# Causal mask: from a TensorE product per score tile to VectorE's maximum pass

**Trace summary.** How to read it: one execution, slowest core, us unless ns; L and a number is a source line. 1 busy time by engine, 2 the same in 40 slices (tenths; PEclk the granted TensorE clock), 3 DMA queues, 4 the chain that set the end, 5 groups by cost and what they waited for, 6 DMA issues and landing times. The chain is left out here.

```text
span 2167.0 us, 33009 instructions
## 1 busy us (share of the span) xinstructions
PE 1903.7 (88%) x9338; PEld 1526.3 (70%) x9338; DVE 1391.4 (64%) x3745; ACT 1035.5 (48%) x2449; POOL 694.6 (32%) x1056
## 2 busy tenths in 40 slices
PE   5664479999999898999899998999889998999898
PEld 4553367777777776777677776777777776777787
DVE  4799965443899875443799984443599995444211
ACT  2466644442576554442467653444266753444111
POOL 0345423330244323330234432332133441433022
PEclk9888789999999999999999999999999999999999
DMA  3222212101223202110232212110133221110164
GB/s 100 90 73 81 95 38 79 36 29 45 77 86 103 92 22 85 36 36 1 87 104 86 86 62 78 36 36 9 56 101 102 87 79 64 37 36 22 47 218 156
DMA packets 75842, 151.22 MB, mean 70 GB/s; under 512 B 9328, under 2 KB 36720, under 8 KB 75696
## 3 DMA queue, kind: packets, MB, share of 16 engines
q1 hardware_dynamic: 65328, 139.04, 19.6%
q10 hardware_dynamic: 10368, 10.49, 1.5%
HBM read 134.16 MB, written 15.34 MB: 69 GB/s over the span
## 5 line engine op out<-in xcount | busy, mean ns | idle before, releaser
L538 PE MATMUL bank<-tT_hi,wgu 128*128 128x512 f32 x800 | 292.6, 426 | 19.4 <-ACT act_g L556 10.3
L1171 DVE BATCH_NORM_STATS2 bn_True<-r_True 128x6 f32<-128x512 f32 x432 | 269.2, 692 | 3.2 <-ACT r_True L1034 3.2
L836 POOL TENSOR_SCALAR r_True<-R_True,tau_True 128x256 f32<-128x256 f32 x432 | 197.0, 475 | 180.4 <-DVE tau_True L1198 180.4
L1430 POOL TENSOR_SCALAR prob_rest<-prob_rest,rinv_rest 128x128 f32<-128x128 f32 x192 | 136.6, 727 | 314.6 <-DVE rinv_rest L1606 314.6
L521 POOL TENSOR_TENSOR act_g<-act_g,cwB 128x512 f32<-128x512 f32 x88 | 112.0, 1272 | 347.8 <-ACT act_g L556 347.8
L1034 ACT ACTIVATE r_True<-R_True,neg_tau_True 128x256 f32<-128x256 f32 x432 | 179.4, 498 | 89.0 <-DVE tau_True L1198 89.0
L891 PE MATMUL bank<-fold_G,wT_True 128*128 128x256 f32 x768 | 176.1, 382 | 26.2 <-ACT R_True L1023 17.0
L538 PEld LDWEIGHTS bank<-tT_hi,wgu 128*128 128x128 f32 x800 | 154.2, 193 | 60.1 <-DVE hidden L564 12.6
L1023 ACT ACTIVATE R_True<-bank,one_less_max_True 128x256 f32<-128x256 f32 x288 | 111.8, 471 | 164.0 <-DVE one_less_max_True L1151 164.0
L548 PE MATMUL bank<-wd,hidden 128*128 128x256 f32 x800 | 189.1, 380 | 1.2 <-DVE hidden L564 1.2
L891 PEld LDWEIGHTS bank<-fold_G,wT_True 128*128 128x128 f32 x768 | 143.0, 190 | 52.2 <-ACT R_True L1023 22.2
(11 more groups left out here) (254 smaller groups left out, 3948.9 us busy)
## 6 DMA issues: line engine op xcount, KB each, us to landing
wgu<-wgu_split SPq DMA_DIRECT2D x100, 512.0 KB, 3.5
wqkv_rest<-in_wqkv SPq DMA_DIRECT2D x45, 384.0 KB, 3.1
wgu_split<-parts SPq DMA_DIRECT2D x25, 512.0 KB, 2.9
wd<-in_wd SPq DMA_DIRECT2D x100, 128.0 KB, 3.5
cwB<-cw_dram SPq DMA_DIRECT2D x32, 256.0 KB, 4.0
whole<-in_wgu SPq DMA_DIRECT2D x25, 256.0 KB, 3.4
wo_rest<-in_wo ACTq DMA_DIRECT2D x3, 2048.0 KB, 10.8
wqkv_first<-in_wqkv SPq DMA_DIRECT2D x15, 384.0 KB, 3.0
```

Source lines behind the costliest of these rows:

```text
L538: last = pe.matmul(self.ps[bank[which]][:, :], self.wgu[:, n % BUFS, w, which, c, :], t[:, c, :], start=(i == 0), stop=(i == len(terms) - 1))
L836: last = pool.tensor_scalar(r[:, i, j, e, :], R[:, pair[i], j, e, :], BIG, tau[:, i, 2 * j + e:2 * j + e + 1], ALU.min, ALU.max)
L1171: dve.bn_stats(bn[:, k % 2, i, j, :], r[:, i, j, :, :].rearrange("p e n -> p n e")).then_inc(m.stats_done, 1)
L1430: pool.tensor_scalar(prob[:, t, 0:w], prob[:, t, 0:w], rinv[:, t:t + 1], 1.0, ALU.mult, ALU.mult).then_inc(m.prob_ready, 1)
```

**Timings so far.**

- time, median of 3 runs: 2168.06 us (2167.26 to 2170.97)
- profiled execution, own time: 2168.89 us
- span of the profile: 2167.0 us
- TensorE matmul busy: 1903.7 us (88%)
- VectorE busy: 1391.4 us (64%)
- ScalarE busy: 1035.5 us (48%)
- GpSimd busy: 694.6 us (32%)
- 820 to 1010 us (second causal stage): TensorE busy: 184.41 of 190 us, granted clock 0.99
- the same stretch: VectorE, ScalarE, GpSimd busy: 83.87, 87.86, 65.02 us

**Reference program.**

```python
scores = jnp.einsum('bqhd,bkhd->bhqk', q, k) / np.sqrt(HD).astype(np.float32)
causal = jnp.tril(jnp.ones((s, s), bool))
scores = jnp.where(causal, scores, jnp.float32(-1000000000.0))
attn = jax.nn.softmax(scores, axis=-1)
ao = jnp.einsum('bhqk,bkhd->bqhd', attn, v).reshape(b, s, H * HD) @ wo
```

**Modification.** The identity and mask matrices in bf16 are gone, and with them one product per score tile. GpSimd builds a mask in SBUF at the start of each causal stage, 128 x 512, zero but for its last 128 columns, which hold 1e30 above the diagonal. The queries are negated when ScalarE copies them out of PSUM. VectorE adds the mask to the negated scores, writes the sum back into the same PSUM bank, and takes the minimum of the row in the same instruction; that minimum is the negated maximum. The exponential takes its input with the scale -1.

```diff
@@ causal_attention, GpSimd
+            pool.memset(mask[:, :], 0.0).then_inc(m.mask_step, 1)
+            pool.wait_ge(m.mask_step, b * 2 + 1)
+            pool.nop(nofuse=True)
+            pool.affine_select(out=mask[:, S - P:S], in_=mask[:, S - P:S], compare_op=ALU.is_ge, fill=1e30,
+                               base=0, pattern=[[-1, P]], channel_multiplier=1).then_inc(m.mask_step, 1)
             pool.tensor_copy(m.x_last[:, :], x_all[:, place(b) * TB + (TB - 1), :]).then_inc(m.last_kept, 1)
@@ causal_attention, TensorE, scores
-                    pe.matmul(ps[t][:, 0:(t + 1) * P], qT[:, t * P:(t + 1) * P], kT[:, 0:(t + 1) * P], start=True, stop=False)
-
-                    pe.matmul(ps[t][:, t * P:(t + 1) * P], ident_bf[:, :], mask_bf[:, :], start=False, stop=True).then_inc(m.scores_done, 1)
+                    pe.matmul(ps[t][:, 0:(t + 1) * P], qT[:, t * P:(t + 1) * P], kT[:, 0:(t + 1) * P], start=True, stop=True).then_inc(m.scores_done, 1)
@@ causal_attention, ScalarE, head
-                for which, (dst, scale) in enumerate(((qT, HD ** -0.5), (kT, 1.0))):
+                for which, (dst, scale) in enumerate(((qT, -(HD ** -0.5)), (kT, 1.0))):
...
-                    act.activation(prob[:, t, 0:w], ps[t][:, 0:w], ACT.Exp, bias=nmax[:, t:t + 1], accum_out=rowsum[:, t:t + 1]).then_inc(m.exp_done, 1)
+                    act.activation(prob[:, t, 0:w], ps[t][:, 0:w], ACT.Exp, bias=nmax[:, t:t + 1], scale=-1.0, accum_out=rowsum[:, t:t + 1]).then_inc(m.exp_done, 1)
@@ causal_attention, VectorE, head
-                    dve.tensor_reduce(nmax[:, t:t + 1], ps[t][:, 0:(t + 1) * P], op=ALU.max, axis=AX.X, negate=True).then_inc(m.max_ready, 1)
+                    dve.nop(nofuse=True)
+                    dve.tensor_tensor_reduce(out=ps[t][:, 0:(t + 1) * P], in0=ps[t][:, 0:(t + 1) * P], in1=mask[:, S - (t + 1) * P:S],
+                                             scale=1.0, scalar=3e38, op0=ALU.add, op1=ALU.min, accum_out=nmax[:, t:t + 1]).then_inc(m.max_ready, 1)
...
+            dve.wait_ge(m.mask_step, b * 2 + 2)
             head(b, 0, 0, 0, first=True)
```

More of the change, by code:

```diff
@@ L160, in setup @@
         tmp = [tile(f"tmp_setup{k}", [P, NT + NC]) for k in range(2)]
-        ident, mask_bias, ident_bf, mask_bf = consts
+        ident = consts[0]
         memory_in, small_in, kv_w_in, q_w_in, o_w_in = (sem(n) for n in ("memory_in", "small_in", "kv_w_in", "q_w_in", "o_w_in"))
@@ L186, in _ @@
             pool.memset(ident[:, :], 0.0).then_inc(const_step, 1)
-            pool.memset(mask_bias[:, :], 0.0).then_inc(const_step, 1)
-            pool.wait_ge(const_step, 2)
+            pool.wait_ge(const_step, 1)
             pool.affine_select(out=ident[:, :], in_=ident[:, :], compare_op=ALU.not_equal, fill=1.0,
                                base=0, pattern=[[-1, P]], channel_multiplier=1).then_inc(const_step, 1)
[L191 to L195, removed]
         @block.scalar
@@ L266, in _ @@
         def _(pe):
-            pe.wait_ge(const_step, 3)
+            pe.wait_ge(const_step, 2)
             for c in range(NC):
@@ L344, in shared @@
     m.norm_step, m.last_kept, m.y_whole = sem("norm_step"), sem("last_kept"), sem("y_whole")
+    m.mask_step = sem("mask_step")
     m.dve_step, m.yn_ready, m.ynT_done, m.tT_ready = sem("dve_step"), sem("yn_ready"), sem("ynT_done"), sem("tT_ready")
@@ L1392, in causal_attention @@
         tile = lambda n, s, d=F32: ctx.enter_context(nc.sbuf_tensor(f"{n}_{where}", s, d))
-        ident, _, ident_bf, mask_bf = consts
+        ident = consts[0]
+        mask = tile("mask", [P, S])
         wo = tile("wo", [P, H, D])
@@ L1663, in program @@
         x_all = tile("x_all", [P, NT, D])
-        consts = (tile("ident", [P, P]), tile("mask_bias", [P, P]), tile("ident_bf", [P, P], BF16), tile("mask_bf", [P, P], BF16))
+        consts = (tile("ident", [P, P]),)
         stats = {"mean": tile("mean", [P, NT]), "scale": tile("scale", [P, NT + NC]), "gains": tile("gains", [P, 4, DC])}
```

**Effect.** The edit saved 1.2% of the run time.

The changed kernel takes 2141.51 us in the median (2139.18 to 2143.68) against 2167.66 us before, measured beside it: 0.9876 of the time, with a 95% interval of 0.9859 to 0.9893. That is 26.2 us less; 2,142 was forecast, between 2,136 and 2,152.

A forecast was written before the change was run, and what follows sets the result against it. TensorE was taken to set the pace of the causal stage, with the VectorE pass inside the slack. Saving 0.40 us a head over 64 heads, about 26 us, gave 2,142 us, between 2,136 and 2,152.

The forecast's parts named there:

- What the products cost TensorE: Scores against the attention product in the causal stage: 0.44 us a head from mask products, 0.40 us expected back.
- That the VectorE pass, which adds the mask and takes the minimum in one instruction, stays off the path: Softmax on VectorE: new pass costs 0 to 0.25 us more a tile, at most 1 us a head, inside the slack.
- the sum: Causal stages: 0.40 us a head on TensorE, for 64 heads about 26 us saved.
- The spare time of 1.7 us in the softmax: GpSimd's scaling ends at 855.33, TensorE first needs the result at about 857.1: 1.7 us spare.
- The way to a slower kernel: Combined VectorE instruction at three times 491 ns: 2.2 us less 0.4 a head, some 110 us more, 2,275 us; slower 0.04.

**Why the prediction was right.**

The main cause, stated outright: TensorE sets the pace of the causal stage, and the four bf16 mask products of a head cost it 0.44 us there. Without them a head takes 10.45 us instead of 10.89, and the four stages together 27.3 us less; the kernel went from 2167.66 to 2141.51 us. With the products put back beside VectorE's masking the head took 10.89 us again and the kernel 2172.19. With the products left out and nothing else changed it took 2139.47, 2.0 us under the changed kernel, whose range of 2139.18 to 2143.68 holds it.

- What the products cost TensorE: forecast as 0.44 us by comparing the scores with the attention product, which has as many columns and no mask, then lowered to 0.40 for fear that the narrow tile's weight loads hide badly. The scores themselves fell by 0.40 us (2.57 to 2.17); another 0.05 came from the attention product behind the last mask product. The first figure was the right one, and the lowering a small error: 60 x 0.04 = 2.4 us.
- Why a product costs 0.11 us: not for its columns. With mask products of 32 columns instead of 128 the stages kept their length (700.0 us against 699.4) and the kernel took 2166.64 us. By the traces it is the weight load of the product behind: with a mask product in between, that load begins 0.06 us ahead of its own product; without one, behind the widest tile, it begins 0.43 us ahead. The mask's own load, 98 ns in the trace, runs beside the score product ahead of it. The Trainium skill, "TensorE: Matmul & The Clock Gate", section "Back-to-back issue gap", says that in a stream of loads and products the spacing is set by both, with about 81 ns for 128 columns. The direction agrees with this trace; the measured cost here is 110 ns. The Trainium skill's gap for a product by itself, in the same section, grows with its columns. That agrees too: from the mask product to the next product it is 0.06 us with 128 columns and 0.02 to 0.03 with 32, but the next product then takes that much longer, and the tiles keep their spacing.
- That the VectorE pass, which adds the mask and takes the minimum in one instruction, stays off the path: right. It takes 500 ns in the mean against 491 for the plain maximum, plus a read of the accumulator of 141 ns, and makes the last exponential 0.18 us later. Ordinary heads, all but the first two of a stage, absorb that. The forecast allowed up to 1 us a head; that term was too large, and harmless.
- What the sum left out: the second head of each stage already waited 0.42 us for GpSimd's scaled probabilities, and waits 0.62 now. That gives back four times 0.2 us; in the second stage this head's scores come 9.11 us behind the first head's instead of 9.34, only 0.23 us sooner. The ledger closes: 60 x 0.44 + 4 x 0.23 = 27.3 us, the 27.3 us that the stages lost.
- How near the number came: 2,142 against 2141.51 us is closer than the terms deserve, and that part is luck. 64 x 0.40 = 25.6 us were forecast where the stages lost 27.3, and a single stretch between two stages, in code that the change leaves alone, took 326.6 or 329.9 us from one profile to the next.
- The spare time of 1.7 us in the softmax, from GpSimd's scaled probabilities to TensorE's transposes of them: that slack was read rightly (1.57 us after the change), but it is not the shortest. ScalarE copies the attention output out of PSUM only after the head's last exponential, and TensorE's second projection needs that bank. With four spare passes of VectorE in each head, which delayed the last maximum by 2.03 us, each head grew by 1.02 us, TensorE waited for that copy and the kernel took 2212.04 us: the slack is about 1.0 us. With two, a delay of 0.83 us, it took 2143.63. The Trainium skill states the order behind it on the same page, section "Architectural detail: the array is 16× 32×32, not 1× 128×128": ScalarE and VectorE work their queues strictly in order. The run with four passes agrees, with the copy starting straight after the late exponential.
- The way to a slower kernel, a combined instruction three times as long as the maximum, did not occur. Its price was set too low: by the measured slack, 3.9 us more would have cost 3.9 - 1.0 - 0.4 = 2.5 us a head, an estimate of some 150 us rather than 110.

**What to carry to other kernels.**

Where TensorE sets the pace, count a small product by what it leaves the next weight load to hide behind, and not by its columns: here 0.11 us each, 256 times. When work moves to an engine with idle time, look for the slack at every reader of that engine's later results, in-order neighbours included: the obvious reader had 1.6 us, the copy behind the exponential 1.0. Loop edges, here the second head, may wait already, and there each delay counts in full.

**What the runs showed of the hardware that was not expected.**

- A bf16 product cut from 128 to 32 columns between fp32 products saved nothing: 0.54, 0.75 and 0.97 us from tile to tile against 0.54, 0.76 and 0.97. What such a product costs is the load of the next weights, which begins only with it.
- An addition of a PSUM and an SBUF operand with write-back to PSUM and a running minimum is hardly longer than a plain row maximum: 500 ns against 491, though a read of the accumulator of 141 ns follows it.
- The stretches between the stages, in code that no run changed, took anything from 320.7 to 322.8 us (first) and from 325.4 to 329.9 us (second and third). The granted clock goes with the length. In the traces of all seven kernels the five late stretches with a mean granted clock of 0.98 took 328.8 to 329.9 us, and the nine with 0.99 took 325.4 to 326.7. In the second stretch TensorE was busy for 295.15 us before (329.92 us, 0.98) and for 291.83 after (326.57 us, 0.99), with the same products. In slices of 20.6 us from its start, the third and the thirteenth show 0.91 and 0.92 before and 1.00 after: there TensorE ran in part at the lower of its two levels, 1.2 GHz instead of 2.4. So some 3.3 us between two profiles go with this clock and not with the change; why it fell in one execution and not in another was not tried.
